# Audio tower with a routed feed-forward: sorted rows for seven of eight batches, and the last batch through all 16 experts

**Trace summary.** How to read it: one execution, slowest core, us unless ns; L and a number is a source line. 1 busy time by engine, 2 the same in 40 slices (tenths; PEclk the granted TensorE clock), 3 DMA queues, 4 the chain that set the end, 5 groups by cost and what they waited for, 6 DMA issues and landing times.

```text
span 511.5 us, 6363 instructions
## 1 busy us (share of the span) xinstructions
PE 309.1 (60%) x1870; PEld 226.1 (44%) x1870; DVE 251.9 (49%) x726; ACT 163.0 (32%) x259; POOL 271.8 (53%) x263
## 2 busy tenths in 40 slices
PE   6686877998999989994410000037777777776000
PEld 5342456754556555653310000027767766665000
DVE  1668984666377678777570000014555445453006
ACT  1477754453445444541000000013333323232000
POOL 2000150727214676778776777701777777777730
PEclk9988895598999999996555555557898888888555
DMA  2391011021211232111026111111222122221048
GB/s 60 75 180 30 1 24 39 1 57 34 47 32 40 45 66 48 31 32 36 18 41 160 23 22 23 19 35 29 58 62 59 51 59 53 55 56 33 27 117 253
DMA packets 61396, 27.25 MB, mean 53 GB/s; under 512 B 52836, under 2 KB 56932, under 8 KB 61252
## 3 DMA queue, kind: packets, MB, share of 16 engines
q1 hardware_dynamic: 53232, 19.95, 17.9%
q0 software_dynamic: 7552, 6.84, 5.3%
q10 hardware_dynamic: 580, 0.07, 0.1%
HBM read 12.72 MB, written 10.96 MB: 46 GB/s over the span
## 4 chain that ended last, share of the span: by engine, by line
POOL 35%; PE 17%; issue 15%; DVE 14%; SPq 7%; DMA 7%; ACT 6%; POOLq 0%; DVEq 0%; ACTq 0%
POOL x_d L419 17%; POOL y_d L433 15%; PE ps L778 4%; PE ps L789 3%; SPq L258 2%; PE ps L730 2%; DMA y<-y_d 2%; ACT th L475 2%; DMA xin<-x_d 2%; SPq L331 2%; DVE th L1011 1%; SPq L260 1%; POOL bn_s L399 1%; PE ps L822 1%; PE ps L901 1%
## 5 line engine op out<-in xcount | busy, mean ns | idle before, releaser
L419 POOL DMA_INDIRECT x_d<-xrow,slot_i x112 | 120.2, 1074 | 36.4 <-issue 36.4
L433 POOL DMA_INDIRECT y_d<-yb,goes_to x108 | 103.4, 958 | 56.6 <-issue 32.3
L901 PE MATMUL ps<-ident,xin 128*64 128x128 f32 x108 | 20.0, 317 | 94.6 <-DMA xin<-x_d 94.2
L609 ACT CAST xg<-ps 64x512 fp32r<-64x512 f32 x27 | 15.6, 579 | 162.5 <-PE ps L901 162.5
L1293 DVE TENSOR_TENSOR xg<-ps,xg 64x512 fp32r<-64x512 f32 x27 | 18.5, 684 | 94.1 <-ACT xg L609 93.8
L545 ACT ACTIVATE att<-ps 108x744 f32<-108x744 f32 (+1 forms) x56 | 43.3, 791 | 53.8 <-PE ps L778 53.8
L901 PEld LDWEIGHTS ps<-ident,xin 128*64 128x64 f32 x108 | 11.4, 124 | 100.1 <-issue 69.6
L789 PE MATMUL ps<-att,xs 108*64 108x372 f32 (+1 forms) x224 | 49.5, 522 | 4.4 <-DVE o_t L1128 3.5
L387 POOL TENSOR_TENSOR ln_c<-h_all,ln_s 108x896 f32<-108x896 f32 x4 | 9.1, 2273 | 77.4 <-DVE ln_s L1052 74.9
L778 PE MATMUL ps<-q_s,k_hi 128*108 128x372 f32 (+1 forms) x112 | 43.1, 385 | 1.8 <-DVE q_s L1121 1.8
L920 PE MATMUL ps<-w_hi,xg 128*128 x108 | 34.8, 347 | 7.2 <-DVE xg L1293 7.1
(11 more groups left out here) (183 smaller groups left out, 603.9 us busy)
## 6 DMA issues: line engine op xcount, KB each, us to landing
xin<-x_d SPq DMA_DIRECT2D x108, 34.0 KB
xs<-xn_all SPq DMA_DIRECT2D x16, 189.0 KB
y<-y_d SPq DMA_DIRECT2D x6, 364.0 KB, 8.4
w_f<-in_L_ffn_w SPq DMA_DIRECT2D x4, 512.0 KB
x_d<-xrow,slot_i POOLq DMA_INDIRECT x112, 2.3
y_d<-yb,goes_to POOLq DMA_INDIRECT x108, 2.2
h<-h_d SPq DMA_DIRECT2D x1, 1484.0 KB, 8.6
xk<-in_x SPq DMA_DIRECT2D x8, 174.0 KB
```

Source lines behind the costliest of these rows:

```text
L419: nc.gpsimd.indirect_dma_start(x_d, bass.IndirectOffsetOnAxis(ap=slot_i[0:rows, b, k, t:t + 1], axis=0), xrow[0:rows, b, t, :], None).then ...
L433: nc.gpsimd.indirect_dma_start(y_d, bass.IndirectOffsetOnAxis(ap=goes_to[g % STORES][:, j:j + 1], axis=0), yb[g % STORES][:, j, :], None). ...
L901: last = nc.tensor.transpose(ps[0:C, 0, j * BLK:(j + 1) * BLK], xin[g % LOADS][:, j, 0:C], ident[:])
```

**Starting point.**

| what | value |
|---|---|
| time, median of 3 (lowest to highest) | 513.7 us (512.98 to 523.67) |
| the profiled execution: time, span | 513.28 us, 511.5 us |
| busy TensorE / VectorE / ScalarE / GpSimd | 60% / 49% / 32% / 53% of the span |
| mean granted TensorE clock | 0.782 of full speed |
| chain that ended last, by engine | POOL 35%, PE 17%, issue 15%, DVE 14%, SPq 7%, DMA 7%, ACT 6% |
| its two longest lines | POOL x_d L419 17%, POOL y_d L433 15% |

**Reference program.**

```python
# x (8, 750, 64); h has 742 rows in each of 8 batches
h = _L0_tok_ref(x, W_qry, W_key, v, b)                   # windowed attention, 9 neighbours
h = h + _L0_attn_ref(_layernorm(h), q_weight)            # sigmoid(q k^T) k
h = h + _L0_ffn_ref(_layernorm(h), gate_w, gate_b, w1, w2, w3)

def _L0_ffn_ref(x, gate_w, gate_b, w1, w2, w3):          # E = 16, HIDDEN = 128
    probs = softmax(einsum('bsd,de->bse', x, gate_w) + gate_b)
    top_probs, top_idx = top_k(probs, 2)
    top_probs = top_probs / sum(top_probs)
    dispatch = sum(one_hot(top_idx, 16) * top_probs[..., None], axis=-2)
    hidden = silu(einsum('bsd,edh->bseh', x, w1)) * einsum('bsd,edh->bseh', x, w2)
    expert_out = einsum('bseh,eho->bseo', hidden, w3)
    return einsum('bseo,bse->bso', expert_out, dispatch)
```

**Change tried.** The last batch leaves the sorted list. Its normalized rows, which TensorE already has transposed for the gates, go through all 16 experts in two chunks of 372 columns, and each expert's result is multiplied by the row's weight for it (zero for 14 of the 16). These weights are transposed, stored to HBM and loaded back spread over 64 partitions for each expert. The sorted part has 98 scatter writes for 112, eleven per step for ten, and 25 groups for 27; its first group waits until the last batch is finished. The gates of all batches are computed in f32r on a high half and a low half of the row, stacked on 128 partitions, against a high and a low half of the gate weights; before, they were f32 matmuls. Cut to the core:

```diff
+NS = NB - 1
+TOKS = NS * NW
-NBLK = (2 * TOK + E * (BLK - 1)) // BLK
-NG = NBLK // GRP
+NG = -(-(2 * TOKS + E * (BLK - 1)) // (BLK * GRP))
+NBLK = NG * GRP
-PP, PJ = 112, TOK // 112
+PP, PJ = 98, 53
-EACH = 10
+EACH = 11
+CH, YJ = 372, 3
+NPE = E // 2
...
 # SyncE: weights of the last batch, out and back; its residual rows
+        sp.wait_ge(dt_sb, 1)
+        sp.dma_start(rows, d_t[0:(NT - 1) * E, :]).then_inc(dt_stored, 16)
...
+        sp.wait_ge(dt_stored, 32)
+        for c in range(2):
+            rows = dt_d[:, c * CH:(c + 1) * CH].rearrange("(p k) n -> k p n", k=2)
+            for k in range(2):
+                sp.dma_start(db[k * C:(k + 1) * C, :, c * CH:(c + 1) * CH],
+                             rows[k].unsqueeze(0).broadcast_to([C, NPE, CH])).then_inc(db_loaded, 16)
...
-        sp.wait_ge(x_scattered, NB * NT * 2 * 16)
+        sp.wait_ge(x_scattered, NS * NT * 2 * 16)
...
 # GpSimd
-        for n in range((NB - 3) * EACH, NB * NT * 2):
+        for n in range((NB - 3) * EACH, NS * NT * 2):
             scatter_x(n)
...
 # ScalarE
-            act.copy(x2_s[:, 0:BK], ps[0:C, 4, 0:BK])
-            act.copy(x2_s[:, BK:NW], ps[0:C, 5, 0:NW - BK]).then_inc(x2_ready, 1)
+            act.copy(x2_s[0:C, 0:BK], ps[0:C, 4, 0:BK])
+            act.copy(x2_s[0:C, BK:NW], ps[0:C, 5, 0:NW - BK]).then_inc(x2hi_sb, 1)
+        def silu(c, e):
+            act.wait_ge(dh_ready, c * E + e + 1)
+            if c * E + e >= 2:
+                act.wait_ge(dprod_done, c * E + e - 1)
+            nc.scalar.activation(d_sil[e % 2][:], ps[:, e % 2, 0:CH], ACT.Silu).then_inc(dsil_done, 1)
...
 # TensorE
-                last = nc.tensor.matmul(ps[0:TW, 7, t * E:(t + 1) * E], x2_s[:, t * TW:(t + 1) * TW], gw_f[:],
-                                        start=True, stop=True)
+                last = nc.tensor.matmul(ps[0:TW, 7, t * 2 * E:(t + 1) * 2 * E], x2_s[:, t * TW:(t + 1) * TW],
+                                        gw_r[:].rearrange("d k e -> d (k e)"), start=True, stop=True)
...
+        def expert(c, e):
+            k = e % 2
+            if c * E + e >= 2:
+                pe.wait_ge(dprod_done, c * E + e - 1)
+            xc = x2_s[:, c * CH:(c + 1) * CH]
+            for j in range(2):
+                nc.tensor.matmul(ps[:, 2 * j + k, 0:CH], w_hi[:, e, j, :], xc, start=True, stop=False)
+                last = nc.tensor.matmul(ps[:, 2 * j + k, 0:CH], w_lo[:, e, j, :], xc, start=False, stop=True)
+            last.then_inc(dh_ready, 1)
+        def project_pair(c, p):
+            pe.wait_ge(dprod_done, c * E + 2 * p + 2)
+            if c * NPE + p >= 2:
+                pe.wait_ge(dscale_done, c * NPE + p - 1)
+            for k in range(2):
+                e = 2 * p + k
+                last = nc.tensor.matmul(ps[k * C:(k + 1) * C, 4 + p % 2, 0:CH], w3_s[:, e, :], d_prod[e % 4][:],
+                                        start=True, stop=True)
+            last.then_inc(dout_done, 1)
...
+        dispatch_t()
         sum_up()
         tables()
         pe.wait_ge(w_split, 1)
+        pe.wait_ge(table_ready, 1)
+        pe.wait_ge(x2_ready, NB)
+        for c in range(2):
+            for p in range(NPE):
+                expert(c, 2 * p)
+                expert(c, 2 * p + 1)
+                if p > 0:
+                    project_pair(c, p - 1)
+                elif c > 0:
+                    project_pair(c - 1, NPE - 1)
+                if p == 2 and c > 0:
+                    collect(c - 1)
+        project_pair(1, NPE - 1)
+        collect(1)
+        pe.wait_ge(dfin_done, 2)
         x_in(0)
...
 # VectorE
+        def x2_low(b):
+            dve.wait_ge(x2hi_sb, b + 1)
+            tt(x2_s[C:128, 0:BK], ps[0:C, 4, 0:BK], x2_s[0:C, 0:BK].bitcast(F32), ALU.subtract)
+            tt(x2_s[C:128, BK:NW], ps[0:C, 5, 0:NW - BK], x2_s[0:C, BK:NW].bitcast(F32), ALU.subtract
+               ).then_inc(x2_ready, 1)
...
             if late:
                 choose(b - 3)
                 place_rows(b - 3)
+            if lag:
+                x2_low(b - 2)
             if tail:
                 residual(b - 1)
...
+        dispatch()
         table()
+        for n in range(2 * NPE):
+            product(n // NPE, 2 * (n % NPE))
+            if n > 1:
+                add(n - 2)
+            product(n // NPE, 2 * (n % NPE) + 1)
+            if n > 0:
+                scale(n - 1)
+            if n == NPE + 2:
+                finish(0)
```

More of the change, by code:

```diff
@@ L41 @@
 BLK, GRP = 128, 4
-NBLK = (2 * TOK + E * (BLK - 1)) // BLK
-NG = NBLK // GRP
-MOST = -(-TOK // BLK)
-SPARE = NBLK - 2 * TOK // BLK + 1
+NS = NB - 1
+TOKS = NS * NW
 XR = C + 4
-CAP, YCAP = TOK + BLK, TOK + (E + SPARE) * BLK
+NG = -(-(2 * TOKS + E * (BLK - 1)) // (BLK * GRP))
+NBLK = NG * GRP
+MOST = -(-TOKS // BLK)
+SPARE = NBLK - 2 * TOKS // BLK + 1
+CAP, YCAP = TOKS + BLK, TOKS + (E + SPARE) * BLK
 LOADS, STORES = 3, 4
-PP, PJ = 112, TOK // 112
+PP, PJ = 98, 53
 PARTS = (0, 14, 27, 40, 53)
-EACH = 10
+EACH = 11
+CH, YJ = 372, 3
+YT = CH // YJ
+NPE = E // 2
 BIG = 3.0e38
-assert NBLK % GRP == 0 and PP * PJ == TOK
+assert PP * PJ == TOKS and NBLK <= 128
 def tile_n(t):
@@ L84, in build @@
     qw_r = at("qw_r", [128, 128], F32R)
-    gw_f = at("gw_f", [C, E])
+    gw_f = at("gw_f", [128, E])
+    gw_r = at("gw_r", [128, 2, E], F32R)
+    stack2 = at("stack2", [128, C])
     gb_row = at("gb_row", [TW, E])
@@ L90, in build @@
     ones = at("ones", [TW, 128])
-    count_i = at("count_i", [128, E + MOST + NB * NT + 1 + E + SPARE], mybir.dt.uint32)
     count_f = at("count_f", [128, E + MOST + NB * NT + 1 + E + SPARE])
@@ L103, in build @@
     w3_s = at("w3_s", [HID, E, C])
+    h_off = place[0]
     h_all = at("h_all", [TW, NB, NT, C])
@@ L106, in build @@
     xn_all = at("xn_all", [TW, NB, NT, C])
-    k_off = place[0]
     xk = at("xk", [KW, NPAIR, NT, 2, C])
@@ L118, in build @@
     wt_sum = at("wt_sum", [TW, 2 * NT])
+    band_off = place[0]
     band_a = at("band_a", [TW, 2 * NT, 13 * WIN])
+    count_i = at("count_i", [128, E + MOST + NB * NT + 1 + E + SPARE], mybir.dt.uint32, offset=band_off)
     band_t = at("band_t", [KW, 2 * NT, TW])
@@ L145, in build @@
     xrow = at("xrow", [TW, NB, NT, XR])
-    x2_s = at("x2_s", [C, NWP])
+    x2_s = at("x2_s", [128, NWP], F32R)
     bn_c = at("bn_c", [TW, NT, C])
@@ L158, in build @@
     att = [at(f"att{p}", [TW, 2, NQ]) for p in range(2)]
+    disp = at("disp", [TW, 2, NT, E])
+    disp_w = at("disp_w", [TW, NT, E])
+    d_t = at("d_t", [NT * E, TW])
     total = at("total", [128, E])
@@ L187, in build @@
     yb = [at(f"yb{k}", [BLK, GRP, C]) for k in range(STORES)]
+    d_sil = [at(f"d_sil{k}", [128, CH]) for k in range(2)]
+    d_prod = [at(f"d_prod{k}", [128, CH]) for k in range(4)]
+    d_res = [at(f"d_res{k}", [128, CH]) for k in range(2)]
+    d_acc = [at(f"d_acc{k}", [128, CH]) for k in range(2)]
+    d_h2 = [at(f"d_h2{k}", [YT, YJ, C]) for k in range(2)]
+    d_fin = [at(f"d_fin{k}", [YT, YJ, C]) for k in range(2)]
     share = at("share", [BLK, 4, GRP])
@@ L194, in build @@
     y1 = at("y1", [PP, PJ, C], offset=w_off)
-    y2 = at("y2", [PP, PJ, C], offset=n_off)
-    h2 = at("h2", [PP, PJ, C], offset=k_off)
+    y2 = at("y2", [PP, PJ, C], offset=h_off)
+    h2 = at("h2", [PP, PJ, C], offset=n_off)
+    db = at("db", [128, NPE, 2 * CH], offset=n_off)
     h2_d = nc.dram_tensor("h2_d", [TOK, C], F32).ap()
+    dt_d = nc.dram_tensor("dt_d", [E, 2 * CH], F32).ap()
     x_d = nc.dram_tensor("x_d", [E * CAP + SPARE * BLK, XR], F32).ap()
@@ L227, in build @@
         sem(n) for n in ("s_ps", "sig_done", "av_done", "o_sb", "ot_ps", "h2_ready", "h2_stored"))
-    centred, sq2, var2, rstd2, xn2_ready, x2t_ps, x2_ready = (
-        sem(n) for n in ("centred", "sq2", "var2", "rstd2", "xn2_ready", "x2t_ps", "x2_ready"))
+    centred, sq2, var2, rstd2, xn2_ready, x2t_ps, x2hi_sb, x2_ready = (
+        sem(n) for n in ("centred", "sq2", "var2", "rstd2", "xn2_ready", "x2t_ps", "x2hi_sb", "x2_ready"))
+    disp_ready, dt_ps, dt_sb, dt_stored, db_loaded, dh2_loaded = (
+        sem(n) for n in ("disp_ready", "dt_ps", "dt_sb", "dt_stored", "db_loaded", "dh2_loaded"))
+    dh_ready, dsil_done, dprod_done, dout_done, dscale_done, dadd_done, dy_done, dfin_done, dout_stored = (
+        sem(n) for n in ("dh_ready", "dsil_done", "dprod_done", "dout_done", "dscale_done", "dadd_done", "dy_done",
+                         "dfin_done", "dout_stored"))
     gate_ps, gate_sb, b_init, routed, rw_ready, chosen_ready, rank_ps, rank_sb, slots_ready = (
@@ L245, in build @@
     out_rows = out.rearrange("b n c -> (b n) c")
-    N_TOK_LOADS, N_W_LOADS = 2 * 2, 2 * 4 + 3
+    N_TOK_LOADS, N_W_LOADS = 2 * 2, 2 * 5 + 2
     block = ctx.enter_context(nc.Block())
@@ L270, in _ @@
             load(qw_f[half, C:128], q_weight)
+            load(gw_f[half, :], gate_w)
             for w, dst in ((w1, w_f[0]), (w2, w_f[1])):
                 load(dst[half, :].rearrange("d (e h) -> d e h", h=HID), w.rearrange("e d h -> d e h"))
```

(145 more changed lines are left out.)

**Estimate beforehand.** Bound by the dense batch up to the groups' start near 328, then GpSimd's writes: 17 us to the first write, 126 us of writes, 20 us tail, 491 us span, about 2 more as time; taken as 490, range 476 to 505.

**Effect.** The edit saved 4.6% of the run time.

The kernel with the change takes 489.56 us (median, 487.69 to 490.64), the kernel before, on the same chip, 513.34 us: the ratio is 0.954, with a 95% interval of 0.951 to 0.958. Executions in the chip's slower state, such as the 523.67 us of the kernel before, are left out of all ratios. The profiled execution took 490.21 us, its span is 488.5 us.

What follows compares the result with a forecast made beforehand.

Steps and rivals of the forecast that it cites:

- the start of the groups: First sorted group on TensorE, 337.88 before: to start after the dense batch near 328, keeping ten of 23 us won.
- the writes: Groups' stage on GpSimd: 25 groups for 27, so 8 indirect writes or 10 us less, leaving 126 us.
- the tail: End of the kernel, after the groups' last write: 20 us.
- its matmul price: Dense batch on TensorE: up to 0.346 us per f32r matmul of 372 columns, an upper price.
- The dense batch, not the scatter, sets the start of the groups: Ahead of the groups: dense batch ends near 328, while sorted rows could enter at 315.
- 270 + 51 + 4 + 4: Dense batch: starts at 270, 51 us for 16 pairs, 4 us gate broadcast, 4 us drain; end put near 328.
- the attention 3 us more: Attention: one more write per step without GpSimd slack and two more VectorE evictions per batch add 3 us.
- The table: Between last batch's routing (260) and dense start (270): dispatch and table, some twenty small operations, two TensorE trips, about 10 us.
- A pair of experts: Dense batch on TensorE: eight matmuls up to 0.346 us and two projections at 0.22 us, together 3.2 us per pair.
- The broadcast of the gate weights: Dense batch: loading the gate weights spread over partitions adds 4 us.
- The other side: TensorE at half clock in the dense batch, pairs over 5 us: groups start at 360, about 522 us; slower 0.07.
- 13 us of slack: Scatter ahead of the groups: 43 writes, 59 us, end about 307, rows enter at 315; dense batch ends near 328.

**Why the prediction was right.**

The main cause of the gain is fewer indirect writes on GpSimd, in two places. Behind the attention 43 writes of sorted rows are left for 62, which frees the groups 11.3 us earlier, at 326.6 for 337.9; and in the groups' stage 100 writes of results stand for 108, which takes 125.0 us from the first to the last for 135.1. With the two groups put back, empty, that was 135.3 us again, and the kernel took 496.7 us. The forecast had 10 us from the start of the groups, 10 us from the writes and 1 us from the tail; measured are 11.3, 10.1 and 0.3 us, and 1.3 us more from a shorter start of the groups' stage. That makes 23.0 us of span for the 21 forecast. By its own sum, a span of 491 us, the forecast would have been 493 us; 3 us were taken off because its matmul price was an upper one, and so it said 490 for a measured 489.56.

*The dense batch, not the scatter, sets the start of the groups.* This was the step on which the sum hung, and it held. With the dense batch left out the groups started at 318.98, so it holds them back by 7.6 us; the kernel took 484.0 us. The forecast of 328 for the end of the dense batch met 326.6. (Its terms, 270 + 51 + 4 + 4, give 329; and the 329.97 that it reads as the last landing of scattered rows is the start of the last write, whose rows landed 4 us later. Neither changes the argument.)

*The terms inside that step were off and cancelled; that the total came so close is in part luck.* The forecast gave the attention 3 us more; the routing of the last batch ended 7.1 us later (264.5 for 257.5). Of this, 4.6 us lie ahead of the first normalization (134.1 for 129.5), and only in part with the change: the kernel with 27 groups, whose gates and load code are the change's, got there 3.2 us earlier. Another 1.4 us lie between the first normalization and the last, where the forecast expected the eleventh write to tell. That is not settled: with ten writes in each step, and the new gates, the stretch took 113.1 us in one kernel and 118.6 in another, for 114.3 with the change and 113.0 before. The last 1.1 us are the new gates' in the last batch's tail, which took 16.0 us, and 15.1 with the gates in f32 again. The table was 9 us for 10.

A pair of experts was put at 3.2 us, from 346 ns for a matmul and 0.22 us for a projection. In the steady stretch it takes 299.44 - 297.11 = 2.33 us; that would be 14 us less over 16 pairs. The timeline of TensorE after shows the price of one 372-column f32r matmul as the distance of two starts, first at half clock, then at full:

```profile
273.99 0.51 PE L1029 MATMUL ps<-x_s,w_lo 128*128 128x372 f32 x1
274.30 0.51 PE L1028 MATMUL ps<-x_s,w_hi 128*128 128x372 f32 x1
...
298.09 0.33 PE L1029 MATMUL ps<-x_s,w_lo 128*128 128x372 f32 x1
298.26 0.33 PE L1028 MATMUL ps<-x_s,w_hi 128*128 128x372 f32 x1
```

0.31 us and 0.17 us. The mean of 346 ns in the page is the length of a record, and the records of neighbours overlap; the distance of starts is the price. It erred the other way for the two projections of a pair: 0.78 us for the 0.44 forecast. The Trainium skill's page "TensorE: Matmul & The Clock Gate", section "Wait — 56ns, not 53.3ns?", has back-to-back starts at the columns divided by the clock, plus about 2.5 ns when warm; an estimate by it is 310 ns at half clock and 158 ns at full. This trace agrees at half clock with 0.31 us, and at full its 0.17 us is 0.01 us more.

The broadcast of the gate weights was put at 4 us. It landed 16.2 us after its last issue, and VectorE stood 7.7 us for it; TensorE stood 6.7 us. The weights are small in HBM, but spread over the partitions they are four loads of 744 KB, 3 MB in all. From 270 to 288 the DMA engines were busy throughout (the last figures: a share of 1.04, as records overlap, and 205 GB/s):

```profile
270.00:288.00 18.00, 9.17 (x36) 6.55 (x36) 4.83 (x16) 2.88 (x6) 13.08 (x13) 0.69 1.04 205
```

Behind the pause TensorE was at half clock again: the mean granted clock from 288 to 300 (third figure from the right) was 0.75 with the change, in the first line here, and 1.00 where nothing waited for the broadcast, in the second:

```profile
288.00:300.00 12.00, 11.71 (x48) 7.78 (x48) 7.74 (x17) 3.84 (x8) 9.26 (x10) 0.75 0.32 60
```

```profile
288.00:300.00 12.00, 12.00 (x63) 7.64 (x64) 9.85 (x21) 4.98 (x11) 9.26 (x10) 1.00 0.29 52
```

In that second kernel, which multiplied by a tile that was already there, the way from the last normalization to the end of the dense batch was 69.3 us for 77.7, 8.3 us less: that, and not 4 us, is what the broadcast cost. The kernel won only 5 us of it (484.55 us): the scatter's side stood at 318.98, and the groups' stage then took 3 us more ahead of its first write, on a TensorE at half clock and with loads that landed later.

Put together, the dense batch started at 273.5 for the 270 forecast and took 53.0 us to the start of the groups for 58. Of the 53.0 us, 16 pairs at 2.33 us are 37.3 and the wait for the broadcast 6.7; the other 9 us are the pairs at half clock, the collecting of the sums and the drain, for which the forecast had 4.

*The other side.* The forecast's way to a slower kernel was a TensorE at half clock throughout the dense batch, at over 5 us for a pair. The granted clock was 1.00 from 300 to 318, so it did not come about; half clock showed only at the start and behind the pause, where a pair took 4.2 us (288.29 to 292.51).

What the forecast did not see is how near the scatter still is. It had 13 us of slack for it (315 against 328); there are 7.6. With ten writes per step the kernel took 495.3 us, with the scatter setting the start again: 6.5 us for the five writes and 5 us of a longer hold on one of them, together more than the slack.

**What to carry to other kernels.**

Work taken off a serial chain pays until the place it moved to ends later than what is left of the chain: here the dense batch cost 5.5 us of what a free one would have given (489.6 us, and 484.0 us without it), and the rest came through. Price matmuls by the distance of their starts, not by the length of their records, and sum the terms of a new stage one by one against the trace, since a total that comes out right can hide three that do not. A small tensor that passes through HBM to be spread over partitions is a large transfer, 3 MB and 16 us here; it should be started well ahead of its use, for it was paid twice, in the wait and in the clock after it.

**What the runs showed of the hardware beyond that.**

GpSimd was held ahead of the 69th indirect write of sorted rows in every kernel: 2.9 us in the kernel before, 2.6 us with the change, 7.9 us with ten writes per step, where the hold fell in the middle of the 3 MB broadcast, and 2.9 us with ten per step and no broadcast. In the changed kernel the hold began at 268.63 and the first broadcast load was issued at 268.93; in the kernel with f32 gates the hold began 0.15 us after that issue (268.05 and 267.90) and was 2.6 us as well. It was long only where the broadcast had been running for 6 us. The Trainium skill's page "DMA: Bandwidth & Descriptors", section "Issuing engines are not separate DMA queues", has the transfers of all issuing engines share the same 16 DMA engines; the runs with and without the broadcast, with 7.9 and 2.9 us, are in keeping with it. They do not show that the hold is the wait for a transfer: what GpSimd is held for at that write was not settled.

The SyncE issues of the same input loads took 17% longer in some kernels than in others, for instance 2.87 us for 2.46 us; they ended at 25.5 with the change, at 23.1 before, and at 22.5 in the run with 27 groups, whose load code is that of the change. This moves all that follows by up to 3 us and was not explained.
